# A recommender tower: the gathers of embedding rows wait by a finer plan of TensorE's work

**Profile.** The page is one execution under the profiler, slowest core; times in us unless marked ns, Lnnn a source line. Parts: engine busy times, 40 slices in busy tenths (PEclk is TensorE's granted clock), DMA queues, the critical chain, the costliest instruction groups (busy, mean ns, idle before and its releaser), DMA issues.

```text
span 511.7 us, 9230 instructions
## 1 busy us (share of the span) xinstructions
PE 388.9 (76%) x3768; PEld 325.1 (64%) x3768; DVE 216.8 (42%) x462; ACT 97.5 (19%) x190; POOL 272.5 (53%) x272
## 2 busy tenths in 40 slices
PE   4887735558389996758769999589608898777996
PEld 3665624547266775648757688478607585766985
DVE  5999701311058881221218893112106796111210
ACT  2334101102011110301211111222102111212222
POOL 6878774525436767145246676452654575554100
PEclk9999956959579999789879999997959999897999
DMA  8996421623326311133144621143412631132231
GB/s 213 254 232 163 127 67 32 127 60 75 88 51 158 88 38 53 22 93 83 35 95 92 154 68 44 36 102 90 100 54 57 158 83 36 37 72 52 64 59 24
DMA packets 71138, 45.24 MB, mean 88 GB/s; under 512 B 53100, under 2 KB 59628, under 8 KB 71096
## 3 DMA queue, kind: packets, MB, share of 16 engines
q1 hardware_dynamic: 60578, 25.80, 22.7%
q0 software_dynamic: 8448, 17.32, 12.5%
q10 hardware_dynamic: 2070, 1.53, 1.3%
HBM read 38.75 MB, written 5.87 MB: 87 GB/s over the span
## 4 chain that ended last, share of the span: by engine, by line
PE 62%; issue 19%; DVE 8%; DMA 5%; another core or an unknown queue 4%; ACT 1%; ACTq 0%; SPq 0%; DVEq 0%
PE ps_hot L701 12%; PE ps_hot L703 11%; PE ps_hot L747 9%; PE ps_dot L747 7%; PE ps_h L760 7%; PE ps_tr L729 7%; DVE onehot L515 6%; PE ps_h L782 4%; DMA dots<-in_tbl 4%; PE ps_h L803 2%; PE ps_hot L718 1%; DVE table_lo L481 1%; DMA dots_scratch<-dots 1%; PE ps_hot L719 1%
## 5 line engine op out<-in xcount | busy, mean ns | idle before, releaser
L471 POOL DMA_INDIRECT rows<-in_tbl,cold_ids x264 | 271.6, 1029 | 208.9 <-issue 71.7
L515 DVE TENSOR_SCALAR onehot<-hot_ids,row_number 125x512 fp32r<-125x512 int32 x336 | 148.2, 494 | 17.1 <-PE ps_hot L703 15.4
L701 PE MATMUL ps_hot<-onehot,table_hi 125*128 125x512 f32 x336 | 137.2, 408 | 22.0 <-DVE onehot L515 12.2
L703 PE MATMUL ps_hot<-onehot,table_lo 125*128 125x512 f32 x336 | 133.2, 396 | 0.0
L701 PEld LDWEIGHTS ps_hot<-onehot,table_hi 125*128 125x128 f32 x336 | 64.1, 191 | 51.4 <-issue 27.9
L747 PE MATMUL ps_hot<-eT 128*54 128x54 f32 x1024 | 48.6, 252 | 62.9 <-issue 56.0
L747 PEld LDWEIGHTS ps_hot<-eT 128*54 128x54 f32 x1024 | 42.3, 166 | 70.4 <-issue 62.2
L531 DVE COPY eT<-ps_tr 128x512 f32<-128x512 f32 (+1 forms) x36 | 23.3, 648 | 117.9 <-remote 54.1
L703 PEld LDWEIGHTS ps_hot<-onehot,table_lo 125*128 125x128 f32 x336 | 64.3, 191 | 11.7
L729 PE MATMUL ps_tr<-ident,rows 128*128 128x128 f32 x264 | 45.1, 296 | 14.7 <-issue 9.0
L760 PE MATMUL ps_h<-zT,w 128*128 128x128 f32 x360 | 52.7, 289 | 0.0
(11 more groups left out here) (39 smaller groups left out, 137.5 us busy)
## 6 DMA issues: line engine op xcount, KB each, us to landing
hot_ids<-in_hot_ids SPq DMA_DIRECT2D x40, 256.0 KB
dots_scratch<-dots SPq DMA_DIRECT2D x62, 87.8 KB
rows<-in_tbl,cold_ids POOLq DMA_INDIRECT x264
zT<-dots_scratch SPq DMA_DIRECT2D x47, 58.5 KB
w<-in_tbl SPq DMA_DIRECT2D x3, 448.0 KB
dots<-in_tbl SPq DMA_DIRECT2D x2, 560.0 KB
dots<-in_tbl SPq DMA_DIRECT2D x2, 448.0 KB
w<-in_tbl SPq DMA_DIRECT2D x1, 560.0 KB
```

What stands on the lines that cost most here:

```text
L471: pool.indirect_dma_start(out=rows[k % NR][:, f, :], out_offset=None, in_=x["cold"][f][:, :], in_offset=bass.IndirectOffsetOnAxis(ap=cold_ ...
L515: dve.tensor_scalar(onehot[:, c % NO, :], hot_ids[h % NI][0:CR, :], row, None, ALU.is_equal).then_inc(onehot_ready, 1)
L701: pe.matmul(ps_hot[h % 2][:, :], table_hi[:, c, :], onehot[:, c % NO, :], start=(c == FROM[h]), stop=False)
L703: pe.matmul(ps_hot[h % 2][:, :], table_lo[:, c, :], onehot[:, c % NO, :], start=False, stop=(c == FROM[h + 1] - 1)).then_inc(onehot_used, 1)
```

**Timings so far.**

| | before |
|---|---|
| time, median of 3 runs | 515.22 us (512.6 to 524.51) |
| the profiled execution's own time | 513.54 us |
| its span | 511.7 us |
| PE busy | 388.9 us (76%) |
| DVE busy | 216.8 us (42%) |
| ACT busy | 97.5 us (19%) |
| POOL busy (264 gathers, 1029 ns each on average) | 272.5 us (53%) |
| chain that ended last | PE 62%, issue 19%, DVE 8%, DMA 5% |
| TensorE's granted clock over the span | 0.897 |

**Task.**

```python
e = jnp.stack([tbl_0[ids[:, 0]], tbl_1[ids[:, 1]], ..., tbl_26[ids[:, 26]]], axis=1)   # 2048 x 27 x 128
dot = jnp.einsum('bnd,bmd->bnm', e, e)
z = dot.reshape(2048, 27 * 27)[:, pairs_below_the_diagonal]                            # 2048 x 351
h = jnp.concatenate([z, dense_ctx], axis=1)                                            # 2048 x 367
h = jnp.maximum(h @ W_top1 + b_top1, 0.0)                                              # 512 wide
h = jnp.maximum(h @ W_top2 + b_top2, 0.0)                                              # 256 wide
y = h @ W_top3
```

**Change tried.** The plan becomes one list of TensorE's points in time order: each chunk of a lookup, each group of transposes, each bank of products. Each second gather of a tile (EVERY is 2; before, the first gather of each group of four) waits for the last point of the list that the plan puts at least LEAD steps ahead of that gather's own place; LEAD goes from 24 to 10. Before, chunks and banks were two lists, each with a wait of its own, and groups of transposes were in none. The waits for a free buffer, and all work on the other engines, stay as they are.

```diff
@@ -89,9 +89,11 @@
 
 
 
+
 FIRST_CHUNK, HALF_STEPS, TILE_STEPS, FIRST_TILE, BANK_STEPS, GATHER_STEPS = 1.3, 5, 23, 12, 2, 3
-FIRST_LOOKUP, FIRST_GATHER, LANDING, LEAD = 15, 9, 5, 24
+FIRST_LOOKUP, FIRST_GATHER, LANDING, LEAD, EVERY = 15, 9, 5, 10, 2
 assert ST == 4 and LAG1 < LAG2 < ST and NCH % NO == 0 and NH % 2 == 0 and NX == 10 and NGX == BACK + 1 == NG - 1
+
 
 
 
@@ -99,22 +101,25 @@
     begun, landed = {}, []
     step = FIRST_GATHER
     for k in range(NS * ST):
-        for f in range(NC if k // ST >= NHALF else NC - 1):
-            begun.setdefault((k, f // TG), step)
-            step += GATHER_STEPS
+        tables = NC if k // ST >= NHALF else NC - 1
+        begun.update({(k, f): step + GATHER_STEPS * f for f in range(0, tables, EVERY)})
+        step += GATHER_STEPS * tables
         landed.append(step + LANDING)
-    chunks, banks = [], []
+    done = [(0, None, None)]
     step = FIRST_LOOKUP
     for n in range(NS):
         for c in range(NCH):
             step += 1 if n else FIRST_CHUNK
-            chunks.append(step)
+            done.append((step, "chunk", NCH * n + c + 1))
         for t in range(ST):
             if n < NHALF and t % 2 == 0:
                 step += HALF_STEPS
-            step = max(step, landed[ST * n + t]) + (FIRST_TILE if n == 0 and t < 2 else TILE_STEPS)
-            banks += [step - BANK_STEPS * (NB_DOT - 1 - b) for b in range(NB_DOT)]
-    return {at: [sum(done <= begin - LEAD for done in of) for of in (chunks, banks)] for at, begin in begun.items()}
+            step = max(step, landed[ST * n + t])
+            short = n == 0 and t < 2
+            done += [(step + (g + 1) * (1 if short else 2), "group", (n, t, g)) for g in range(NG if n >= NHALF else NGX)]
+            step += FIRST_TILE if short else TILE_STEPS
+            done += [(step - BANK_STEPS * (NB_DOT - 1 - b), "bank", NB_DOT * (ST * n + t) + b + 1) for b in range(NB_DOT)]
+    return {at: max(i for i in range(len(done)) if done[i][0] <= max(begin - LEAD, 0)) for at, begin in begun.items()}, done
 
 
 def pair_rows():
@@ -450,8 +455,8 @@
             pool.wait_ge(ident_zero, 1)
             pool.affine_select(out=ident[:, :], in_=ident[:, :], compare_op=ALU.not_equal, fill=1.0, base=0,
                                pattern=[[-1, P]], channel_multiplier=1).then_inc(ident_ready, 1)
-            reach = within_reach()
-            chunks_done = banks_done = 0
+            reach, done = within_reach()
+            reached = 0
             for k in range(NS * ST):
                 n, t = k // ST, k % ST
                 if k in (0, ST):
@@ -462,12 +467,15 @@
                     g = f // TG
                     if f % TG == 0 and n0 >= 0 and g < groups(n0):
                         pool.wait_ge(transposed[t0], groups_through(n0, g))
-                    if f % TG == 0 and reach[k, g][0] > chunks_done:
-                        chunks_done = reach[k, g][0]
-                        pool.wait_ge(onehot_used, chunks_done)
-                    if f % TG == 0 and reach[k, g][1] > banks_done:
-                        banks_done = reach[k, g][1]
-                        pool.wait_ge(dot_done, banks_done)
+                    if f % EVERY == 0 and reach[k, f] > reached:
+                        reached = reach[k, f]
+                        step, kind, of = done[reached]
+                        if kind == "chunk":
+                            pool.wait_ge(onehot_used, of)
+                        elif kind == "bank":
+                            pool.wait_ge(dot_done, of)
+                        else:
+                            pool.wait_ge(transposed[of[1]], groups_through(of[0], of[2]))
                     pool.indirect_dma_start(
                         out=rows[k % NR][:, f, :], out_offset=None, in_=x["cold"][f][:, :],
                         in_offset=bass.IndirectOffsetOnAxis(ap=cold_ids[:, k, f:f + 1], axis=0),
```

**Forecast.** The prediction took TensorE to bound the kernel, idle in the tiles while gathers run. It summed 515 - 16 (shorter trains) + 8 (late rows) = 507 us, 8 times in 10 between 490 and 525.

**Effect.** Faster: a run takes 4.9% less time than it did.

The changed kernel takes 490.5 us, median of 10 runs (485.8 to 494.36); the kernel before, in the same rounds, 517.51 us. The ratio is 0.9507, with a 95% interval of 0.9455 to 0.9559: 5% faster, some 27 us, over three times the forecast gain of 8.

What follows compares the result with a forecast made beforehand.

Steps and rivals of the forecast that it cites:

- the idle time put down to "issue": TensorE's idle time ahead of the products, 56.0 us on ps_hot and 12.8 us on ps_dot, read as caused by unbroken gather trains.
- the train of sixteen hardly shrinks: Last tile of the third supertile: five gathers plus six of the next are released together, and groups let six more follow.
- 1 to 2 us saved in each of some ten tiles, 10 to 20 us: In the tiles, ordinary trains of eight gathers break into pieces of two to six, worth 10 to 20 us in all.
- the lookups stay as they are: In the lookups, the change was to leave the time as it was, with no gain or loss.
- the shorter lead costs 6 to 12 us of late rows: Tiles 3, 11 and 15: last gathers released about 6 us later, 2 to 4 us of each showing as TensorE waiting.
- TensorE is starved of instructions: In the tiles, TensorE was said to lack instructions while gathers run in an unbroken train, as in a 15.71 us stall.

**Why the prediction was right in direction and three times too small.**

**What caused the gain.** The kernel became 27 us faster (517.51 to 490.5 us) where 8 us were forecast. Gathers take time from TensorE: with none behind the first four tiles the kernel took 409.16 us, and its later tiles 10.5 to 13.0 us where they had taken 11.2 to 28.7. What a gather in a tile costs rises with the length of the unbroken train in that tile: over seven traces 0.27 us for each gather in trains of one or two, 0.64 in threes and fours, 0.84 in fives to eights, 1.15 in thirteen and more. The change makes the trains in the tiles shorter and the pace in the lookups more even. It takes both halves of the finer waiting: a wait before every second gather, and points inside a tile to wait for. The finer waits with the old lead of 24 took 489.82 us, as the whole change (490.5); with the finer list but a wait at each fourth gather the kernel took 517.74 us; with a wait at each second gather but the old lists 515.68 us; with the shorter lead alone 520.05 us. The kernel before took 516 to 518 us beside them. So the gain is shown to come from the finer waits; how TensorE is held while gathers run is not (below).

**A part that the forecast had no term for: TensorE's clock.** In the profiled execution with the finer waits and the old lead the mean granted clock is 0.920, 0.897 before, and TensorE is busy for less time:

```profile
PE 378.7 (78%) x3768; PEld 317.6 (65%) x3768; DVE 215.9 (44%) x462; ACT 97.1 (20%) x190; POOL 272.4 (56%) x272
```

Its span is 23.5 us shorter than before (488.2 us), 13.3 us of it idle time and 10.2 us busy time; TensorE's busy time at the lower of its two clock levels, 1.2 GHz, is 43.7 us where it was 62.6. The median of the mean granted clock, over all runs for which it is on record, is 0.906 for the changed kernel and 0.886 for the kernel before.

**Right: the idle time put down to "issue" (TensorE waits for nothing that the profile shows) comes from gathers, and breaking their trains takes some of it away.** Ahead of the first products it fell from 56.0 to 19.3 us in the kernel without the later gathers. In the changed kernel it stayed there (58.9 us), and over five kinds of TensorE's work together it fell from 90.0 to 67.7 us. In the long stall of the kernel before, the last gather ends at 380.55 us and the products begin at 382.80. In the changed kernel the same train ends at 361.83, and the products begin 4.1 us behind it, at 365.93, though no gather is issued in between; why they begin so late there is not shown.

**Right: the train of sixteen hardly shrinks.** The last tile of the third supertile has fifteen gathers in a row and took 28.3 us, 28.7 before.

**Right in the sum, but not in its parts: 1 to 2 us saved in each of some ten tiles, 10 to 20 us.** In the profiled executions the sixteen tiles together save 14.0 us, but two of them give 14.7: the first behind the first lookup (7.5 us) and the first behind the second (7.2 us), where a train ran out of the lookup into the tile; in the second supertile sixteen gathers in a row ran from 184.2 to 205.1 us across the lookup's end at 190.8. I had looked at the trains inside the tiles only. Of the other fourteen tiles seven save 0.2 to 2.3 us and seven lose 0.6 to 2.4; in the three that lose most, two to four more gathers begin than before. That the sum agrees is luck. Of the twelve tiles of the later supertiles only five had trains of eight or more inside them, and four had trains of four already.

**Wrong: the lookups stay as they are.** The second to fourth took 126.1 us together where they had taken 132.2. A wait at each second gather on the old lists brings the same 126.5 us there, so it is the even pace of the gathers that helps. Without gathers these lookups take 115.7 us together: gathers had cost 16.5 us there, which I had not seen, since TensorE's waits in a lookup look small.

**Wrong: the shorter lead costs 6 to 12 us of late rows.** TensorE waits 5.2 us for rows in all, in two places, 4.06 us of it in the tile with the long train, where it stood 10.09 us afterwards in place of 15.71. With the lead put back to 24 TensorE waits for no rows, the tile with the long train takes 28.3 us all the same, and the kernel is as fast (489.82 us): the wait only took the place of a stall, and the lead is worth nothing measurable in either direction. This term, set against the gain, was about half of the error: without it the sum would have been 499 us, where 490.5 was measured. The lookups' 6 us are the next largest part.

**Not borne out: TensorE is starved of instructions.** The prediction read the idle time as TensorE short of its next instructions. In the long stall of the kernel before, the last transpose of the tile is recorded at 365.03 us and sixteen matmuls of layer 2 right behind it, to 367.10. VectorE's copy that waits for the transpose, and ScalarE's read of layer 2, begin 17 us later:

```profile
365.03 0.27 PE L729 MATMUL ps_tr<-ident,rows 128*128 128x128 f32 x1
```

```profile
382.30 0.29 DVE L531 COPY eT<-ps_tr 128x128 f32<-128x128 f32 x1 [17.64 <-remote]
```

```profile
384.53 0.63 ACT L581 ACTIVATE h<-ps_h,b 128x128 f32<-128x128 f32 x2 [12.21 <-remote]
```

TensorE had these instructions long before their results were there, so what was missing was not, or not only, the next instruction. The products that followed were waiting for this copy, and "issue" is the name that the list of waits gives to it. The Trainium skill says in "Perfetto Trace Analysis" (Summary: the profiler window per engine type) that for TensorE the start is that of the operand prefetch and the end is an estimate; the first two rows agree as to the end, which is recorded 17 us ahead of the copy that waits for it. What holds TensorE while gathers run is open: no run here separates its reads of operands, its instruction stream and its signals. The Trainium skill's page "Runtime: NRT & Kernel Launch" (Instruction fetch mechanics) has instructions refilled in blocks of 16 KiB; of the two instruction queues on the profile's page one agrees, with 30 packets and 0.49 MB before and after, and the other has 12 packets and 0.10 MB, half as much each. In the stall, from 367 to 383 us, the queues that moved anything are these two:

```profile
q0 software_dynamic: 385, 0.79, 17.1%
q1 hardware_dynamic: 610, 0.46, 10.6%
```

No block of instructions came in that stretch, and the next one starts at 383.73 us, after the products had begun at 382.80. So no block's arrival ended this stall; it says nothing of instructions that had already come.

**What to carry to other kernels.**

Price gathers on GpSimd by what they take from TensorE, and not by GpSimd's own idle time: a run without them shows it. Then keep their trains short, by waits that TensorE's progress meets often, in the lookups as well as in the tiles; a wait that releases four at a time, or one that makes GpSimd fall behind so that the rest comes in one train, gives the gain back. When a hold is moved, follow the gathers to where they go next: the shorter lead alone saved 5 and 7 us in two tiles and lost 16 us in five others.

**What the runs showed of the hardware that was not expected.**

- A gather's cost to TensorE is not fixed: in a tile it is 0.27 us in pairs with pauses and 1.15 us in trains of thirteen and more, close to the 1.25 us between two issues, so that a long train there lengthens the tile by almost as long as it lasts. In a lookup of the kernel before it is 0.12 to 0.26 us.
- Pairs with a pause are free in a lookup: with GpSimd waiting for each second gather to land, lookups with 16 or 17 gathers took 38.5 to 38.7 us, without gathers 38.5 to 38.6, and with 27 or so close together 41.2 to 45.3.
- Stalls go with a lower clock as well as with idle time. Without the later gathers TensorE's busy time for the same matmuls fell from 388.9 to 354.9 us, its mean granted clock rose from 0.897 to 0.941, and its busy time at 1.2 GHz fell from 62.6 to 25.7 us. The 34 us of busy time are about a third of the 106 us that the gathers cost, the rest is idle time. By an estimate the clock is about half of the 34 us: 64 products took 3.47 us at 1.2 GHz and 1.90 at 2.4 in the changed kernel, so 37 us less at the lower level are worth some 18; the other half is not accounted for.
